# A graph layer that waits for its rows piece by piece, with later weights prepared inside its ramp

### What does this kernel compute?

```python
x = x + _L0_gnn_ref(_layernorm(x), adj, L0_gnn_W, L0_gnn_a)
x = x + _L0_ffn_ref(_layernorm(x), L0_ffn_ln_w, L0_ffn_ln_b, L0_ffn_W, L0_ffn_b)
x = x + _L1_gnn_ref(_layernorm(x), adj, L1_gnn_W, L1_gnn_a)
x = x + _L1_ffn_ref(_layernorm(x), L1_ffn_Wr, ...)

def _L0_gnn_ref(h, adj, W, a):
    Wh = h @ W
    s_i, s_j = Wh @ a[:128, 0], Wh @ a[128:, 0]
    e = leaky_relu(s_i[:, :, None] + s_j[:, None, :], 0.2)
    e = where((adj > 0) | eye, e, -inf)
    return elu(softmax(e, -1) @ Wh)

def step(h):                       # the chain, 30 times
    h = h + 0.01 * tanh(h)
    h = h * sigmoid(h)
    return _layernorm(h, ln_w, ln_b) @ W.T + b
```

### What was edited?

Each piece of x gets a semaphore of its own. Graph 0 waits for piece 0, graph 4 for piece 1, graph 8 for pieces 2 to 7. Ahead of the pipeline only adjacency and the weights of layer one are prepared. VectorE prepares the chain's weights ahead of its body 0, and those of the second graph layer ahead of its body 3. TensorE does its share of the first ahead of its body 1, of the second ahead of its body 3, in PSUM banks 6 and 7, and waits ahead of its body 4 for VectorE to have read them.

```diff
-        s_x = sem("x_loaded")
+        s_x = [sem(f"x_loaded_{k}") for k in range(XCH)]
...
-            start(v)
...
                 if a:
+                    start(v, a)
                     for t in range(HB):
...
             for s in range(-1, lo):
+                if head:
+                    head(eng, s)
                 body(S4(s, s % 4))
...
-            for n in range(2):
-                v.wait_ge(s_prepT, 2 * n + 1)
-                link(nc.vector.tensor_copy(gWT[n][:], ps[:, 0, 0:C]))
...
+            graph_weights(v, link, 0, 0, 1, 1)
...
+        def graph_weights(v, link, n, wide_bank, small_bank, have):
+            v.wait_ge(s_prepT, have)
+            link(nc.vector.tensor_copy(gWT[n][:], ps[:, wide_bank, 0:C]))
+            v.wait_ge(s_prepT, have + 1)
+            link(nc.vector.tensor_copy(Wext[n][:, 0:C], gW[n][:]))
+            nc.vector.tensor_scalar(Wext[n][:, C + 1:C + 2], ps[:, small_bank, 0:1], ALPHA, None, ALU.mult)
+            link(nc.vector.tensor_copy(Wext[n][:, C:C + 1], ps[:, small_bank, 0:1]))
+            link(nc.vector.tensor_copy(wa2[n][:], ps[:, small_bank, 1:2]))
+            link(nc.vector.tensor_scalar(Wa2b[n][:], ones[:], wa2[n][:], None, ALU.mult))
+
+        def chain_weights(v):
+            link = prep_link(v)
             v.wait_ge(s_w2, 16 * 4)
...
-            v.wait_ge(s_prepT, 5)
-            nc.vector.tensor_copy(WT[:], ps[:, 0, 0:C])
+            link(nc.vector.tensor_copy(v3h[:, 3:4], v3[:, 3:4]))
+            v.wait_ge(s_prepT, 3)
+            nc.vector.tensor_copy(WT[:], ps[:, 6, 0:C])
             for i in range(4):
-                last = nc.vector.tensor_copy(vrow[:, i * C:(i + 1) * C], ps[0:3, 1, 0:C])
+                last = nc.vector.tensor_copy(vrow[:, i * C:(i + 1) * C], ps[0:3, 7, 0:C])
             last.then_inc(s_ready, 1)
...
+        def vector_head(v, s):
+            if s == 0:
+                chain_weights(v)
+            if s == 3:
+                graph_weights(v, prep_link(v), 1, 6, 7, 4)
+
+        def tensor_head(t_, s):
+            if s == 1:
+                t_.wait_ge(s_prep, CHAIN_LINKS)
+                nc.tensor.transpose(ps[:, 6, 0:C], fWc[:], ident[:])
+                nc.tensor.matmul(ps[0:3, 7, 0:C], v3[:, 0:3], ident[:], start=True, stop=True).then_inc(s_prepT, 1)
+            if s == 3:
+                t_.wait_ge(s_ready, 1)
+                nc.tensor.transpose(ps[:, 6, 0:C], gW[1][:], ident[:]).then_inc(s_prepT, 1)
+                t_.wait_ge(s_prep, CHAIN_LINKS + 1)
+                nc.tensor.matmul(ps[:, 7, 0:2], gWT[1][:], gA[1][:], start=True, stop=True).then_inc(s_prepT, 1)
+            if s == 4:
+                t_.wait_ge(s_prep, CHAIN_LINKS + 5)
...
+        def x_chunk(v, a):
+            if isinstance(a.i, int):
+                n = B // XCH
+                if a.i % n == 0 and a.i <= 2 * n:
+                    for k in range(a.i // n, XCH if a.i == 2 * n else a.i // n + 1):
+                        v.wait_ge(s_x[k], 16)
```

More of the change, by code:

```diff
@@ L162, in build_program @@
         vvar = sb("vvar", [P, 2, 16])
+        XCH = 8
         s_w1 = sem("graph_weights_loaded")
@@ L200, in build_program @@
         block = ctx.enter_context(nc.Block())
-        WLOADS = 22
-        XCH = 8
         def loads(sp):
@@ L214, in loads @@
                 sp.dma_start(X[:, k * n * C:(k + 1) * n * C].rearrange("p (t c) -> p t c", c=C),
-                             xs[:, k * n:(k + 1) * n, :]).then_inc(s_x, 16)
+                             xs[:, k * n:(k + 1) * n, :]).then_inc(s_x[k], 16)
                 if k == 0:
@@ L228, in loads, with graph_vector @@
             sp.dma_start(b2[:, E, :], b2s.rearrange("(a c) -> a c", a=1).broadcast_to([P, C])).then_inc(s_w3, 16)
-        def graph_vector(v, n, start, tail):
+        def graph_vector(v, n, start, tail, head=None):
             g = gs[n]
-            start(v)
             def body(s):
@@ L310, in body @@
                                             ALU.mult).then_inc(g["hn"], 1)
-            graph_pipeline(v, body, tail)
+            graph_pipeline(v, body, tail, head)
         def graph_pool(p, n):
@@ L341, in graph_pool, with graph_tensor @@
             graph_pipeline(p, body)
-        def graph_tensor(t_, n):
+        def graph_tensor(t_, n, head=None):
             g = gs[n]
@@ L386, in body @@
                     last.then_inc(g["wh_ps"], 1)
-            graph_pipeline(t_, body)
+            graph_pipeline(t_, body, None, head)
         def graph_scalar(a_, n):
@@ L441, in graph_scalar, with graph_pipeline, pipeline4 @@
             graph_pipeline(a_, body)
-        def graph_pipeline(eng, body, tail=None):
-            pipeline4(eng, body, B, tail)
-        def pipeline4(eng, body, total, tail):
+        def graph_pipeline(eng, body, tail=None, head=None):
+            pipeline4(eng, body, B, tail, head)
+        def pipeline4(eng, body, total, tail, head=None):
             lo, un = 8, 4
@@ L727, in prep_vector, with prep_link, link @@
             link(nc.vector.tensor_scalar(cap[:, 0], edge[:], -1.0, BIG, ALU.add, ALU.mult))
-            for n in range(2):
-                v.wait_ge(s_prepT, 2 * n + 1)
-                link(nc.vector.tensor_copy(gWT[n][:], ps[:, 0, 0:C]))
[L731 to L736, removed]
+            graph_weights(v, link, 0, 0, 1, 1)
+        prep_links = [0]
+        def prep_link(v):
+            def link(ins):
+                prep_links[0] += 1
+                ins.then_inc(s_prep, 1)
+                v.wait_ge(s_prep, prep_links[0])
+            return link
+        def graph_weights(v, link, n, wide_bank, small_bank, have):
[8 more added lines that the diff above has]
+        def chain_weights(v):
+            link = prep_link(v)
             v.wait_ge(s_w2, 16 * 4)
@@ L753, in prep_vector @@
             link(nc.vector.tensor_copy(v3[:, 1:2], v3h[:, 1:2]))
-            nc.vector.tensor_copy(v3h[:, 3:4], v3[:, 3:4]).then_inc(s_prep, 1)
-            v.wait_ge(s_prepT, 5)
-            nc.vector.tensor_copy(WT[:], ps[:, 0, 0:C])
+            link(nc.vector.tensor_copy(v3h[:, 3:4], v3[:, 3:4]))
+            v.wait_ge(s_prepT, 3)
+            nc.vector.tensor_copy(WT[:], ps[:, 6, 0:C])
             for i in range(4):
-                last = nc.vector.tensor_copy(vrow[:, i * C:(i + 1) * C], ps[0:3, 1, 0:C])
+                last = nc.vector.tensor_copy(vrow[:, i * C:(i + 1) * C], ps[0:3, 7, 0:C])
             last.then_inc(s_ready, 1)
-        PREP = 5 + 10 + 14 + 1
+        def vector_head(v, s):
[15 more added lines that the diff above has]
+                t_.wait_ge(s_prep, CHAIN_LINKS + 5)
+        GRAPH_LINKS = 5 + 5
+        CHAIN_LINKS = GRAPH_LINKS + 15
         def prep_tensor(t_):
@@ L765, in prep_tensor @@
             t_.wait_ge(s_w1, 16 * 5)
[L766 to L776, removed]
+            nc.tensor.transpose(ps[:, 0, 0:C], gW[0][:], ident[:]).then_inc(s_prepT, 1)
+            t_.wait_ge(s_prep, 5 + 1)
+            nc.tensor.matmul(ps[:, 1, 0:2], gWT[0][:], gA[0][:], start=True, stop=True).then_inc(s_prepT, 1)
+            t_.wait_ge(s_prep, GRAPH_LINKS)
         rows_in = [nc.dram_tensor(f"rows_in{h}", (NCH * R, CR), F32, kind="Internal").ap() for h in range(PARTS)]
@@ L1400, in _ @@
             prep_vector(v)
-            v.wait_ge(s_prepT, 5)
-            graph_vector(v, 0, lambda v: v.wait_ge(s_x, 16 * XCH),
-                         lambda k: chain_stats(v, k - 2) if k in (2, 3) else None)
+            graph_vector(v, 0, x_chunk,
+                         lambda k: chain_stats(v, k - 2) if k in (2, 3) else None, vector_head)
             chain_vector(v)
             v.wait_ge(fs["out"], G)
-            graph_vector(v, 1, lambda v: None,
+            graph_vector(v, 1, lambda v, a: None,
                          lambda k: route_stats(v, k - 2) if 2 <= k <= 5 else None)
@@ L1425, in _ @@
             prep_tensor(t_)
-            t_.wait_ge(s_ready, 1)
-            graph_tensor(t_, 0)
+            graph_tensor(t_, 0, tensor_head)
             t_.wait_ge(gs[0]["hn"], B)
```

### Where does the old version spend its time?

The page is one execution under the profiler, slowest core; times in us unless marked ns, Lnnn a source line. Parts: engine busy times, 40 slices in busy tenths (PEclk is TensorE's granted clock), DMA queues, the critical chain, the costliest instruction groups (busy, mean ns, idle before and its releaser), DMA issues.

```text
span 1717.6 us, 39601 instructions
## 1 busy us (share of the span) xinstructions
PE 1481.7 (86%) x10393; PEld 1248.0 (73%) x10393; DVE 1348.7 (79%) x5442; ACT 1253.7 (73%) x2796; POOL 1313.7 (76%) x1164
## 2 busy tenths in 40 slices
PE   3776069999999999999999997765489789999998
PEld 2665058888888888888888886654477679989985
DVE  4999999999999999999999995999945234344539
ACT  2777279999999999999999994776133445556642
POOL 3776379999999999999999994776377777744564
PEclk9999579999999999999999998999569899999999
DMA  8300000000000000000000000000312222222273
GB/s 251 130 0 0 0 1 1 0 0 0 0 0 0 0 0 0 0 0 0 0 0 0 0 0 1 1 0 1 98 52 62 75 79 87 86 68 69 72 221 107
DMA packets 81988, 62.84 MB, mean 37 GB/s; under 512 B 12752, under 2 KB 71120, under 8 KB 81936
## 3 DMA queue, kind: packets, MB, share of 16 engines
q1 hardware_dynamic: 72848, 43.48, 9.1%
q0 software_dynamic: 9088, 18.76, 3.2%
HBM read 28.89 MB, written 33.32 MB: 36 GB/s over the span
## 4 chain that ended last, share of the span: by engine, by line
PE 60%; POOL 17%; issue 10%; DVE 9%; ACT 2%; SPq 1%; DMA 1%; POOLq 0%; DVEq 0%; ACTq 0%
PE ps L672 28%; PE ps L685 12%; PE ps L668 7%; POOL rows_in L1031 7%; PE ps L1192 5%; PE ps L1181 4%; POOL rows_out L1274 3%; POOL rstd L322 2%; POOL spare L339 2%; DVE X L1319 2%; DVE ps L508 1%; POOL nr L332 1%; POOL spare L331 1%; DVE fst L487 1%; PE ps L1041 1%
## 5 line engine op out<-in xcount | busy, mean ns | idle before, releaser
L672 PEld LDWEIGHTS ps<-WT,GTr 128*128 128x128 f32 x3840 | 448.3, 192 | 101.7 <-ACT GTr L598 100.8
L672 PE MATMUL ps<-WT,GTr 128*128 128x128 f32 x3840 | 494.1, 282 | 0.0
L524 DVE BATCH_NORM_STATS2 cst<-wide 128x6 f32<-128x128 f32 x1920 | 416.3, 279 | 42.0 <-ACT wide L593 39.0
L651 POOL TENSOR_TENSOR wide<-wide,vr 128x512 f32<-128x512 f32 x360 | 415.9, 1183 | 9.4
L646 POOL TENSOR_TENSOR vr<-vvar,half 128x16 f32<-128x16 f32 x120 | 347.9, 2899 | 51.0 <-DVE vvar L554 51.0
L593 ACT ACTIVATE wide<-TH 128x512 f32<-128x512 f32 x480 | 315.4, 657 | 28.4 <-DVE TH L516 28.4
L516 DVE TENSOR_TENSOR TH<-ps,TH 128x512 f32<-128x512 f32 x480 | 325.5, 678 | 0.0
L598 ACT COPY GTr<-ps 128x512 f32<-128x512 f32 x480 | 285.5, 596 | 23.4 <-PE ps L685 9.8
L587 ACT ACTIVATE TH<-ps 128x512 f32<-128x512 f32 x480 | 293.8, 612 | 10.6 <-DVE ps L508 10.6
L685 PE MATMUL ps<-ident,wide 128*128 128x128 f32 x1920 | 252.0, 275 | 56.7 <-POOL wide L651 52.4
L685 PEld LDWEIGHTS ps<-ident,wide 128*128 128x128 f32 x1920 | 219.6, 143 | 58.5 <-issue 54.0
(11 more groups left out here) (186 smaller groups left out, 2197.3 us busy)
## 6 DMA issues: line engine op xcount, KB each, us to landing
small<-rows_in SPq DMA_DIRECT2D x78, 130.0 KB, 2.2
rows_in<-empty SPq DMA_DIRECT2D x2, 4940.0 KB, 20.2
X<-in_x SPq DMA_DIRECT2D x8, 512.0 KB, 7.2
wide<-rows_out SPq DMA_DIRECT2D x16, 256.0 KB, 5.2
spare<-rows_out SPq DMA_DIRECT2D x16, 256.0 KB, 5.0
out<-X SPq DMA_DIRECT2D x16, 256.0 KB, 2.4
rows_out<-cap,ydst POOLq DMA_INDIRECT x156, 2.3
spare<-in_L_ffn_W1p SPq DMA_DIRECT2D x8, 256.0 KB, 5.8
```

Of the source, the lines that this page charges most:

```text
L524: nc.vector.bn_stats(cst[:, k, 4 * j + i, :], GG[:, q, j, i * C:(i + 1) * C]).then_inc(fs["bn"], 1)
L651: nc.gpsimd.tensor_tensor(gg, gg, vr[:, k, lo:hi].unsqueeze(2).broadcast_to([P, hi - lo, C]), ALU.mult).then_inc(fs["scaled_p"], 1)
L672: last = nc.tensor.matmul(ps[:, j, i * C:(i + 1) * C], GTr[:, 4 * r + j, i * P:(i + 1) * P], WT[:], start=False, stop=(i == 3), skip_group ...
```

### How fast was the old version?

| What | Value |
|---|---|
| Median of three executions | 1718.92 us |
| The profiled execution, and its span in the trace | 1719.8 us, 1717.6 us |
| Busy: PE, DVE, ACT, POOL | 1481.7, 1348.7, 1253.7, 1313.7 us |
| First stretch, 0 to 23.3 us: busy DVE, PE, POOL, ACT | 8.75, 2.92, 3.01, 1.28 us |
| Steady stretch of layer one, 60 to 80 us: busy DVE, ACT, POOL, PE | 18.73, 15.80, 15.43, 14.08 us of 20 |

### What was expected?

VectorE's start, waiting until 23.31 us for x's eighth piece, was taken as the bound. Starting 14.0 us sooner less an 8.5 us slip gave 5.5 us, some lost to slow TensorE pieces: 1713.9 us, range 1710.5 to 1718.0.

### What happened to the run time?

The edit hardly moved the run time (-0.37%).

The changed kernel took 1712.62 us, the median of six executions (1711.23 to 1714.25), beside 1718.73 us for the kernel before in the same rounds (1717.83 to 1721.0). That is 6.1 us less, a ratio of 0.9963 with a 95% interval of 0.995 to 0.9976. The profiled execution of the changed kernel has a span of 1711.2 us, 6.4 us less than the span of before.

The account below looks back on a forecast made before the run.

Parts of the forecast that it names:

- 5.5 us of gain less a little: Whole kernel: 14.0 us earlier start less 8.5 us slip, some of it lost to slow TensorE pieces in the ramp.
- What bounds the front: Before graph 0: VectorE's statistics wait until 23.31 us for x's eighth piece; graph 0 could start near 9.3 us, 14.0 sooner.
- What the moved preparation costs: In the ramp: little preparation is free, as VectorE runs it in program order; graph 2's scores slip 8.5 us.
- my 8.5: Graph 2's scores: forecast at 23.3 us after the start, against 14.8 us before, a slip of 8.5 us.
- 8 us for graph 1's statistics: Start of the ramp: transposes behind graph 0's matmuls put graph 1's statistics some 9 us after the start, not 1.
- less 3 us: In the ramp: its own bubbles take back about 3 us of the delay to graph 1's statistics.
- plus 3 us: At body 3: the layer-two weights again wait for TensorE to finish graph 2 and cost some 3 us.
- Slow TensorE pieces: In the ramp: TensorE's pieces run slowly longer, losing some of the 5.5 us; no separate size given.
- The step that failed: After the ramp: graphs and later phases keep their pace, so the end moves by as much as the ramp.

### Why the prediction came out as it did

The prediction was 1713.9 us, with a range of 1710.5 to 1718.0; 1712.62 us was measured. The direction and the size held: 5.5 us of gain less a little were forecast, 6.1 us came. The main cause of the outcome is that graph 0 starts before all of x is there, and that stalls in the ramp take back about 9 of the 13.9 us. Three numbers show it: the whole change saves 6.1 us; with nothing but the separate waits for the pieces of x the kernel took 1711.92 us, 6.3 us less than its kernel before; with the preparation in the ramp but graph 0 still waiting for all of x it took 1726.94 us, 8.7 us more.

**What bounds the front.** I said that VectorE's wait for the eighth piece of x sets the start, and that graph 0 would then start near 9.3 us. It started at 9.39 us, right behind the last weight of layer one, and waited for no load. A wait that I had not named stood behind it: VectorE idled 0.81 us for the load of the chain's bias before the chain's preparation could begin.

**What the moved preparation costs.** I said that it isn't free, as VectorE runs it in program order, and that graph 1's statistics would come some 9 us after the start. They came 8.7 us after it. For graph 2's scores I put 23.3 us after the start; 22.7 us was measured, against 14.8 us before. The slip of 7.9 us was 0.6 us less than my 8.5. My own terms, 8 us for graph 1's statistics, less 3 us, plus 3 us, add up to 8.0 us and not to 8.5. Two runs split the slip. With the chain's preparation alone in the ramp graph 1's statistics came 7.7 us later after the start than before the change and graph 2's scores, at 19.55 us, only 4.75 us later. So the ramp takes back 3.0 us, as I had said, and the layer-two weights cost 3.1 us, where I had said some 3. With the chain's transposed weights read back from PSUM two bodies later, and all else as in the change, graph 2's scores came at 19.7 us. So, if the two parts simply add, 3.0 of the 4.75 us come from the read-back being placed behind TensorE's work on graph 0, and not from the linked instructions themselves. That kernel took 1709.73 us.

The Trainium skill, "Trainium Architecture — The Big Picture", section "What this means for kernel authors", says that a matmul on TensorE doesn't block a copy on VectorE unless a semaphore stands between them. The trace agrees: the 2.01 us in which VectorE stood ahead of the copy of WT end with TensorE's matmul for v3, and with the same wait placed two bodies later that idle time is gone.

**Slow TensorE pieces.** I said that some of the gain would be lost while TensorE's pieces run slowly longer into the ramp. The two matmuls on Wa2b took 1.22 us for graphs 0 to 2 before and 0.70 us for graphs 3 to 6, and in the changed kernel 1.22 us for graphs 0 to 3 and 0.70 us for graphs 4 to 6. The rows of graphs 2 and 3 before, and of graphs 3 and 4 after:

```profile
35.58 1.22 PE L380 MATMUL ps<-spare,Wa2b 128*128 128x256 f32 x2 [0.46 <-ACT spare L411]
39.38 0.70 PE L380 MATMUL ps<-spare,Wa2b 128*128 128x256 f32 x2 [0.61 <-ACT spare L411]
```

```profile
33.62 1.22 PE L378 MATMUL ps<-spare,Wa2b 128*128 128x256 f32 x2 [2.52 <-ACT spare L409]
38.52 0.70 PE L378 MATMUL ps<-spare,Wa2b 128*128 128x256 f32 x2 [0.46 <-ACT spare L409]
```

Between graph 2 and graph 7 the gain fell from 6.1 to 4.9 us, all of it by graph 4. In the run with the layer-two weights ahead of graph 0 the fast pieces also began with graph 4, and the stretch from graph 2's to graph 7's scores took 20.7 us, against 21.7 us in the changed kernel and 20.5 us before. So some 0.9 of the 1.2 us go with the layer-two weights inside the ramp, which by graph 7 cost 4.0 us and not the 3 that I had put down, and 0.3 us are left for the slow pieces and all else.

**The step that failed.** I said that from the ramp on the graphs and the later phases keep their pace, so that the end moves by as much as the ramp. That held only roughly. In the two traces the gain was 4.9 us after the ramp, 7.4 us at the scores of the last graph, 6.0 us at the end of the chain and 6.4 us at the end. Most of these shifts go with the granted clock. In the profiled execution of before it fell to 0.50 for a few microseconds at a time (0.83 on average in 80 to 100 us, 0.88 in 150 to 164 us), in that of after it stayed at 1.00 from 56 to 166 us. The half clock that begins at the end of the layer ended 4.6 us sooner, though it had begun 8 us sooner.

Every one of the six traces has one low stretch around graph 7 (0.79 on average in 52 to 60 us before, 0.79 in 48 to 56 us after). Beyond it they differ: the kernel with the separate waits alone has a second one (0.81 and 0.76 in the windows 60 to 64 and 64 to 68 us), that with the layer-two weights ahead of graph 0 a late one (0.70 in 148 to 152 us), those with the early start taken away and with the late read-back none up to 160 us. One trace for each kernel can't show whether that belongs to the kernel. The executions of one kernel differ too: among eight of the kernel before, the fastest took 1716.43 us with a mean granted clock of 0.949, the slowest 1721.44 us with 0.944. So of the 6.1 us, 4.9 are shown as the change's own work in the ramp; the last 1.2 us are less than one kernel's executions differ by, and that the clock makes them is likely but not shown. In the four other kernels, too, the gain at graph 7's scores and the gain in the median time lie within 1.3 us of each other: -9.2 and -8.7 us with the early start taken away, 6.7 and 6.3 us with the separate waits alone, 8.4 and 8.5 us with the late read-back, 7.1 and 8.4 us with the layer-two weights ahead of graph 0.

The forecast of 5.0 us in all is thus nearer to what the ramp gave (4.9 us) than to the whole difference, and that it lies so near is in part luck: I put the slip at graph 2 0.6 us too high, and what is lost behind it 0.7 us too low (0.5 for 1.2 us).

**What I didn't see.** The prediction priced the two halves of the change as one. From the same rows it could have priced the separate waits alone: start at 17.03 us, when the last preparation ended, instead of 23.31, with the ramp unchanged, which is 6.3 us. That is more than the 5.5 us that I gave to both together.

### What carries over to other kernels?

Price every part of a change by itself: here an early start was worth 6.3 us with the preparation left in place, and moving 7.8 us of preparation (5.7 for the chain, 2.1 for layer two) into the pipeline's ramp to start 7.4 us sooner still (9.39 instead of 16.74 us) added nothing. A round trip between two engines cost less in front of this pipeline (VectorE idled 1.09 us ahead of WT) than inside its ramp, where it waited behind a body of the other engine (2.01 us). The rows, of before and after:

```profile
15.96 0.29 DVE L756 COPY WT<-ps 128x128 f32<-128x128 f32 x1 [1.09 <-PE ps L776]
```

```profile
17.10 0.29 DVE L763 COPY WT<-ps 128x128 f32<-128x128 f32 x1 [2.01 <-PE ps L778]
```

So issue the request in one body and read the answer a body or two later. That alone, without a single instruction less, took the kernel from 6.1 to 8.5 us under the kernel before. Layer two's preparation ahead of the pipeline and the chain's in the ramp gave 8.4 us; the two together were not tried.

### What was not expected of the hardware?

In the ramp the window rows give the granted clock as 1.00 from the start, but the same two matmuls on Wa2b took 1.22 us in the first graphs and 0.70 us later, in the traces of all six kernels. Where the column does record a change, at the start of the chain, 16 matmuls on WT took 3.78 us at 0.50 and 2.05 us at 1.00 in the changed kernel, a like ratio. The clock column of the first tens of microseconds therefore can't be read as the speed of the matmuls; their durations can. The Trainium skill, "TensorE: Matmul & The Clock Gate", section "What's actually happening", has 1.2 GHz as the default and says that activity releases the throttle; the durations of this case agree, and the column does not until later.

At the end of the first graph layer TensorE ran out of work at 171.5 us before and at 164.2 us after, and the clock column fell to 0.50 about 3 us behind it in both. It came back to 1.00 at 239.8 us and 235.2 us, well into the time in which TensorE is busy again. The phase that reached this point 7.4 us sooner left the slow clock only 4.6 us sooner.
